# Attention context computed token-major with the softmax sums in a 129th column, then turned and gated by two engines

**Trace summary.** The page is one execution under the profiler, slowest core; times in us unless marked ns, Lnnn a source line. Parts: engine busy times, 40 slices in busy tenths (PEclk is TensorE's granted clock), DMA queues, the critical chain, the costliest instruction groups (busy, mean ns, idle before and its releaser), DMA issues.

```text
span 2991.3 us, 48811 instructions; the slowest of 8 cores (2987.5 to 2991.3 us)
## 1 busy us (share of the span) xinstructions
PE 2876.8 (96%) x14460; PEld 1356.7 (45%) x14460; DVE 1737.1 (58%) x3889; ACT 918.7 (31%) x1489; POOL 1383.3 (46%) x1506
## 2 busy tenths in 40 slices
PE   6799999999999999998999889999999999999998
PEld 5344444444444444445665534444444444444443
DVE  5865656565555556456776686565555555555533
ACT  4122222222222222344663412222222222222232
POOL 1555556555556564500201065555556565555420
PEclk8999999999999999999999999999999999999999
DMA  7242323232323230630313034223323232323133
GB/s 158 49 64 56 62 55 64 55 62 54 58 47 62 54 64 29 94 70 1 39 21 40 6 60 70 57 45 59 61 55 62 57 62 55 63 43 55 33 67 141
DMA packets 147807, 172.69 MB, mean 58 GB/s; under 512 B 61920, under 2 KB 135264, under 8 KB 139360
## 3 DMA queue, kind: packets, MB, share of 16 engines
q0 software_dynamic: 132224, 84.98, 23.1%
q10 hardware_dynamic: 14464, 81.44, 7.4%
q1 hardware_dynamic: 864, 3.15, 0.4%
HBM read 245.54 MB, written 8.91 MB: 85 GB/s over the span
## 4 chain that ended last, share of the span: by engine, by line
PE 82%; DVE 10%; issue 5%; ACT 1%; DMA 1%; ACTq 1%; DVEq 0%; POOL 0%; POOLq 0%
PE psp L616 68%; PE psb L616 7%; PE pbb L616 6%; DVE ARN L1278 2%; DVE VACC L1263 2%; DVE CTXN L1272 1%; ACTq L1131 1%; DVE VH L1265 1%; PE pbb L629 0%; DVE ARN L1420 0%; ACT QH L1105 0%; DVE VACC L1260 0%; DMA WA<-wk_t 0%; DVE VACC L1156 0%; ACTq L1128 0%
## 5 line engine op out<-in xcount | busy, mean ns | idle before, releaser
L1287 DVE SCALAR_TENSOR_TENSOR X<-psp,X 128x512 f32<-128x512 f32 x512 | 352.5, 688 | 590.9 <-PE psp L616 590.5
L1041 ACT ACTIVATE CTXH<-psb 128x512 bf16<-128x512 f32 x512 | 305.6, 597 | 1001.9 <-PE psb L616 996.2
L1041 ACT ACTIVATE EXPT<-psb 128x512 bf16<-128x512 f32 x512 | 305.4, 597 | 786.8 <-PE psb L616 784.2
L616 PE MATMUL psp<-WB,ARN 128*128 128x512 bf16 x1792 | 421.0, 381 | 12.3 <-DVE ARN L1278 7.8
L616 PE MATMUL psp<-WA,XN 128*128 128x512 bf16 (+1 forms) x2048 | 417.1, 353 | 13.9 <-DVE VACC L1263 13.7
L1263 DVE SCALAR_TENSOR_TENSOR VACC<-psp,GTM,VACC 128x128 f32<-128x128 f32 x1536 | 419.5, 341 | 2.6 <-DVE VACC L1263 1.8
L547 POOL TENSOR_TENSOR SCR<-SCR,CTXH 128x512 f32<-128x512 f32 x224 | 271.4, 1212 | 273.0 <-ACT CTXH L1041 272.0
L616 PE MATMUL psp<-ARN 128*128 128x512 bf16 x1536 | 363.2, 380 | 10.2 <-DVE VACC L1263 5.0
L1260 DVE TENSOR_SCALAR VACC<-psp,GTM 128x128 f32<-128x128 f32 x512 | 173.0, 347 | 343.8 <-PE psp L616 331.9
L547 POOL TENSOR_TENSOR SC<-SC,CTXH 128x512 f32<-128x512 f32 x224 | 264.6, 1181 | 208.2 <-ACT CTXH L1041 207.8
L616 PE MATMUL psp<-ARN,XN 128*128 128x512 bf16 x1280 | 300.7, 382 | 13.4 <-DVE VACC L1263 13.4
(11 more groups left out here) (158 smaller groups left out, 3129.2 us busy)
## 6 DMA issues: line engine op xcount, KB each, us to landing
ARN<-gsc ACTq DMA_DIRECT2D x64, 1024.0 KB, 6.2
WA<-fv POOLq DMA_DIRECT2D x96, 128.0 KB, 3.1
WB<-fo POOLq DMA_DIRECT2D x96, 128.0 KB, 3.1
ARN<-fo POOLq DMA_DIRECT2D x96, 128.0 KB, 3.1
ARN<-fv POOLq DMA_DIRECT2D x80, 128.0 KB, 3.1
WB<-fv POOLq DMA_DIRECT2D x80, 128.0 KB, 3.1
WA<-fo POOLq DMA_DIRECT2D x64, 128.0 KB, 3.1
y<-X ACTq DMA_DIRECT2D x16, 512.0 KB, 6.0
```

The lines of the kernel that those rows point to most:

```text
L616: return pe.e.matmul(out, lhsT, rhs, start=start, stop=stop, skip_group_check=True)
L1041: S.es.on(act.e.activation(ES(r), BS[r % 2], AF.Exp, scale=SCALE_FFN))
L1287: S.o_ev.on(v.scalar_tensor_tensor(x, PSB[BANK["o", n, j]], 0.5, x, ALU.mult, ALU.add))
```

**Old kernel.**

| what | value |
|---|---|
| device time, median of 3 (lowest, highest) | 3011.09 us (2992.57, 3159.92) |
| the profiled execution: time, span | 2992.87 us, 2991.3 us |
| TensorE busy (matmul) | 2876.8 us, 96% |
| TensorE weight loads | 1356.7 us, 45% |
| VectorE busy | 1737.1 us, 58% |
| ScalarE busy | 918.7 us, 31% |
| GpSimd busy | 1383.3 us, 46% |
| chain that ended last | TensorE 82%, VectorE 10%, issue 5% |
| granted TensorE clock, mean of cores | 0.99 |

**Reference program.**

```python
q = einsum('bsd,hpd->bhsp', x, q_w); k = ...            # 8 heads of 128
xv = einsum('bsd,hedp->bshep', x, v_w)                  # 8 experts per head
v = einsum('bshep,bshe->bhsp', xv, gate_v)              # top-2 gates
att = softmax(einsum('bhqp,bhkp->bhqk', q, k) * SCALE)
ctx = einsum('bhqk,bhkp->bqhp', att, v)
weighted = ctx[:, :, :, None, :] * gate_o[..., None]
out = einsum('bshep,hepd->bsd', weighted, o_w)
x = x + 0.5 * ffn(layernorm(x)); x = x + attn(layernorm(x)); x = x + 0.5 * ffn(layernorm(x))
```

**Patch.** The exponentials become the stationary operand and the values the moving one, so that the context comes out with tokens on the partitions. Each value tile has a 129th column that holds 2.0, and its result is twice the sum of the exponentials. One step of the context is four matmuls of 129 columns in place of one of 512. ScalarE copies the sums and the unscaled context out of PSUM, TensorE turns the context (four transposes) in step 1 of the next slot, ScalarE copies the turned context to CTXN, and VectorE and GpSimd each multiply two of the four parts by the gates. The scale 1/(2 sum) is one reciprocal of 4 columns and is applied in the eviction of the output groups, as a scalar of each partition. GpSimd's additions, the ones matmuls, the two activations and the float32 ones are gone. The context takes both `pbt` banks in every slot, where the slots used them in turn. The place of the gating moves from step 4 to step 1 of the slot.

```diff
-        placed = early + [(2, ("den", n - 1))] + middle + [(4, ("ctx", n - 1))] + late
+        placed = ([p for p in placed if p[0] < 1] + [(1, ("turn", n - 1))] + [p for p in placed if p[0] >= 1])
+    if n == 1:
+        placed.append((0, ("twos", 1)))
...
-        VH = sb("VH", 128, T, BF16)
+        VH = sb("VH", 128, NT * 129, BF16)
...
-            def add_exponentials(f, n, t2):
...
+            def gated_context(f, n):                      # GpSimd
+                m = SL(f, n)
+                gp.wait_ge(S.tt_ev, m + 1)
+                gp.wait_ge(S.gbc, m + 1)
+                gp.wait_ge(S.o_ps, m * 8)
+                for tl in range(2, 4):
+                    S.gctx2.on(gp.e.tensor_tensor(*gating(tl), ALU.mult))
...
-            def denominators(f, n):
-                if n >= SUMMED:
-                    return
...
-                S.dn_ps.on(mm(PSB[b], ONESF[:, :], DEN[n % 2][:, 0:512], True, True))
+            def turn_context(f, n):
+                b = BANK["turn", n]
+                m = SL(f, n)
+                pe.wait_ge(S.cs, m + 1)
+                pe.wait_bank(freed, b)
+                for tl in range(4):
+                    last = pe.e.transpose(PSB[b].bitcast(BF16)[:, tl * 128:(tl + 1) * 128],
+                                          CTXT(n)[:, tl * 128:(tl + 1) * 128], IDT[:, :])
+                S.tt_ps.on(last)
...
                 if t2 == 0:
-                    pe.wait_bank(freed, ("t", n % 2))
-                last = mm(BCTX[n % 2], VHB(h)[:, t2 * 128:(t2 + 1) * 128], ES(r), t2 == 0, t2 == NT - 1)
+                    pe.wait_bank(freed, ("t", 0))
+                    pe.wait_bank(freed, ("t", 1))
+                for tl in range(4):
+                    c0 = (tl // 2) * 512 + (tl % 2) * 129
+                    last = mm(BCTX[:, c0:c0 + 129], ES(r)[:, tl * 128:(tl + 1) * 128],
+                              VHB(h)[:, t2 * 129:(t2 + 1) * 129], t2 == 0 and tl % 2 == 0, t2 == NT - 1)
...
-                        if n >= SUMMED:
-                            add_column_sums(f, r)
...
-            def reciprocal_denominators(f, n):
...
+            def keep_context(f, n):                       # ScalarE, before the exponential of step 2
...
+                S.sums.on(act.e.copy(SUMS(n).rearrange("p (k t o) -> p k t o", k=2, o=1), ctx[:, :, :, 128:129]))
+                act.wait_ge(S.tt_ps, m - 1)
+                S.cs.on(act.e.copy(CTXT(n).rearrange("p (k t c) -> p k t c", k=2, c=128), ctx[:, :, :, 0:128]))
+
+            def keep_turned(f, n):                        # ScalarE, before the exponential of step 4
...
+                S.tt_ev.on(act.e.copy(CTXN[:, :], PSB[BANK["turn", n]].bitcast(BF16)[:, 0:512]))
...
             def gated_context(f, n):                      # VectorE
...
-                S.cs.on(v.tensor_tensor(CTXN[:, :], BCTX[n % 2], RDEN, ALU.mult))
...
+                dve.wait_ge(S.sums, m + 1)
+                S.rc.on(v.reciprocal(RC(n), SUMS(n)))
+                dve.wait_ge(S.tt_ev, m + 1)
...
-                for tl in range(4):
...
+                for tl in range(2):
+                    S.gctx.on(v.tensor_tensor(*gating(tl), ALU.mult))
...
-                S.o_ev.on(v.scalar_tensor_tensor(x, PSB[BANK["o", n, j]], 0.5, x, ALU.mult, ALU.add))
+                S.o_ev.on(v.scalar_tensor_tensor(x, PSB[BANK["o", n, j]], RC(n)[:, j // 2:j // 2 + 1], x,
+                                                 ALU.mult, ALU.add))
```

More of the change, by code:

```diff
@@ L63 @@
     "gt_ps", "gt_ev", "qk_ps", "qk_ev", "qk0_ev", "v_ps", "vacc", "vh", "s_ps", "es", "ctx_ps",
-    "den", "dn_ps", "lden", "rden", "cs", "gctx", "o_ps", "o_ev",
+    "twos", "sums", "cs", "tt_ps", "tt_ev", "rc", "gctx", "gctx2", "o_ps", "o_ev",
     "g1_ps", "g1_ev", "kp_ps", "qp_ps", "vp_ps", "gp_ps", "pq_ev", "vev",
@@ L174, in final_groups @@
         yield ("o", NSL - 2, j)
-    yield ("den", NSL - 1)
-    yield ("ctx", NSL - 1)
+    yield ("turn", NSL - 1)
     for j in range(8):
@@ L183, in bank_numbers @@
     banks = {}
[L184 to L192, removed]
+    turn = 0
+    for n, group in ([(0, g) for k in range(4) for g in prologue_groups(k)] + [(0, g) for g in lead_groups()]
+                     + [(n, g) for n in range(NSL) for _, g in slot_groups(n)]):
+        if group[0] not in ("twos", "gate", "ln"):
+            banks[group] = turn
+            turn = (turn + 1) % (4 if n < NSL - 1 else 3)
+    for group in final_groups():
+        if group[0] == "turn":
+            banks[group] = 4
+        elif group[1] == NSL - 1:
             banks[group] = 2 + group[2] % 2
-        elif group[0] not in ("ctx", "ln"):
-            banks[group] = narrow % 2
-            narrow += 1
+        else:
+            banks[group] = group[2] % 2
     return banks
@@ L207 @@
 }
-HAND_PE = ("o5 o6 o7 O0 g0 O1 k0 O2 k1 O3 t4 O4 q0 t5 O5 q1 t6 O6 t7 O7 t8 v0 t9 v1 t10 g1 t11 g2 "
+HAND_PE = ("o5 o6 T0 o7 O0 g0 O1 k0 O2 k1 O3 t4 O4 q0 t5 O5 q1 t6 O6 t7 O7 t8 v0 t9 v1 t10 g1 t11 g2 "
            "t12 t13 t14 t15 g3").split()
-HAND_DVE = ("h1 o5 o6 o7 c s8 O0 g0 s9 O1 s10 O2 s11 v2 O3 k0 p4 O4 s12 k1 p5 O5 h2 s13 p6 O6 s14 p7 O7 "
+HAND_DVE = ("h1 o5 o6 c o7 s8 O0 g0 s9 O1 s10 O2 s11 v2 O3 k0 p4 O4 s12 k1 p5 O5 h2 s13 p6 O6 s14 p7 O7 "
             "s15 v3 p8 h3 p9 p10 e0 g1 p11 e1 q0 q1 g2 p12 p13 p14 p15 g3").split()
@@ L230, in build_program @@
     inp("ident", [128, 128], BF16); inp("triu", [128, 128], BF16)
-    inp("onesb", [128, 128], BF16); inp("onesf", [128, 128], F32)
+    inp("onesb", [128, 128], BF16)
     gsc = nc.dram_tensor("gsc", [2 * 4 * 64, 512], BF16)
@@ L251, in build_program @@
         KH = sb("KH", 128, T, BF16)
-        VH = sb("VH", 128, T, BF16)
-        U1 = sb("U1", 128, T, F32)
+        VH = sb("VH", 128, NT * 129, BF16)
+        U1 = sb("U1", 128, T + 8, F32)
         EXPT = sb("EXPT", 128, 1024, BF16)
@@ L261, in build_program @@
         LNS = sb("LNS", 128, 64, F32)
+        RCS = sb("RCS", 128, 12, F32)
         IDT = sb("IDT", 128, 128, BF16)
@@ L264, in build_program @@
         ONESB = sb("ONESB", 128, 128, BF16)
-        ONESF = sb("ONESF", 128, 128, F32)
         VACC = sb("VACC", 128, 256, F32)
         CTXN = sb("CTXN", 128, 512, BF16)
+        UNIT = sb("UNIT", 128, 1, F32)
         ROUTE = sb("ROUTE", 128, 1, F32)
@@ L272, in build_program @@
             psr("psb4", 128, 512, F32)[:, :], psr("psb5", 128, 512, F32)[:, :]]
-        PBB = [psr(f"pbb{i}", 128, 1024, BF16) for i in range(2)]
+        PBT = psr("pbt", 128, 2048, BF16)
+        PBB = [PBT[:, i * 1024:(i + 1) * 1024] for i in range(2)]
         G1 = KH
@@ L433, in build_program @@
         BKT = PBB[0]
-        BST = PBB[1][:, :].bitcast(F32)
+        BST = PBB[1].bitcast(F32)
         def ES(r):
@@ L445, in NB, with norm_bank @@
         def NB(ln, i):
-            return 0 if ln == 1 and i < 4 else i % 2
+            return PSB[3].bitcast(BF16) if ln == 1 and i < 4 else PBB[i % 2]
+        def norm_bank(ln, i):
+            return 3 if ln == 1 and i < 4 else ("t", i % 2)
         GSCR = ARN[:, 0:4096].bitcast(F32)
@@ L458, in build_program, with CTXT, SUMS, RC @@
         GBC = ARN[:, 4096:8192]
-        RDEN = GOTM[:, :].bitcast(F32)
-        DEN = (SCR, SC2)
         BS = PSB[4:6]
-        BCTX = (PBB[0][:, :].bitcast(F32), PBB[1][:, :].bitcast(F32))
+        BCTX = PBT[:, :].bitcast(F32)
+        def CTXT(n):
+            return GOTM[:, (n % 2) * 512:(n % 2 + 1) * 512]
+        def SUMS(n):
+            return LNS[:, 48 + 4 * (n % 2):52 + 4 * (n % 2)]
+        def RC(n):
+            return RCS[:, 4 * (n % 3):4 * (n % 3) + 4]
+        def gating(tl):
+            c = slice(tl * 128, (tl + 1) * 128)
+            return (GCTX.rearrange("p (x t) -> p x t", x=E)[:, :, c],
+                    CTXN[:, c].rearrange("p (o t) -> p o t", o=1).to_broadcast([128, E, 128]),
+                    GBC.rearrange("p (x t) -> p x t", x=E)[:, :, c])
         def KHB(h):
-            return KH[:, :] if h % 2 == 0 else UB[:, 2048:4096]
+            return KH[:, :] if h % 2 == 0 else UB[:, 2064:4112]
         def VHB(h):
-            return VH[:, :] if h % 2 == 0 else UB[:, 0:2048]
+            return VH[:, :] if h % 2 == 0 else UB[:, 0:2064]
         def QK0(f, wi, g):
@@ L586, in pool_program @@
                     for t2 in range(NT):
-                        if t2 > 0 and n < SUMMED:
-                            add_exponentials(f, n, t2)
+                        if n > 0 and t2 == 1:
+                            gated_context(f, n - 1)
                         if n == 0 and t2 == 2:
@@ L597, in pool_program @@
                                 cast_piece(p)
+                gated_context(f, NSL - 1)
                 if f == 0:
@@ L623, in norm_tile @@
             def norm_tile(ln, i):
-                b = NB(ln, i)
                 pe.wait_ge(S.ident_in, 1)
                 pe.wait_ge(S.ln_xst, ln * NT + i + 1)
-                pe.wait_bank(freed, ("t", b))
+                pe.wait_bank(freed, norm_bank(ln, i))
                 for dc in range(ND):
```

(68 more changed lines are left out.)

37 lines of the change are left out of this document (4 added, 33 removed).

**Estimate beforehand.** TensorE, busy 96% of the span and in fixed order, was taken to bound the kernel. Net 27 us less work and 4 us from waits, about 31 in all, turn 2992 into 2961 us, range 2935 to 2995.

**Effect.** The changed kernel takes 2917.0 us (median; 2916.9 to 2918.1), 75.6 us or 2.5% less than the 2992.6 us of the kernel before. The recorded ratio is 0.970 (95% interval 0.966 to 0.975), a little lower, because it also counts executions of the kernel before of 3011 and 3014 us, which lie above the 2991 to 2993.5 us that it takes when every core is granted a TensorE clock of 0.99; all that follows compares with 2992.6 us. The predicted range of 2935 to 2995 us does not hold the time.

The account below looks back on a forecast made before the run.

Parts of the forecast that it names:

- Ones matmuls, 48 + 28 us taken away: On TensorE, removing 56 float32 ones matmuls saves 48 us and 128 column-sum matmuls of the last four slots 28 us.
- The new context step: On TensorE, 1024 context steps go from 0.216 to four times 0.062, 0.248 us each, together adding 33 us.
- The transposes: On TensorE, 256 added transposes of the context at 0.062 us each cost 16 us.
- The fear that weight loads would set the pace at 0.39 us: Context matmuls: unhidden 98 ns weight loads make a step 0.39 us, 145 us more, about 3105; slower by over 2%: 0.07.
- With GpSimd's additions gone, VectorE may run a little faster: Value evictions, mostly in the first slot: 40.5 us of TensorE waits, where little changes but VectorE may run a little faster.
- 4 us for all waits: TensorE's waits on other engines, all counted together: a gain of 4 us.
- ScalarE's copies ahead of a slot's first context: A slot's first context waits about 1 us, hidden by a 1.7 us group except in the last head's first slot.
- The waits for the gated context: TensorE waits 13.6 us for the gated context, and some of that goes.
- those for value evictions: TensorE's 40.5 us of waits for value evictions fall mostly in the first slot, where little changes.
- GpSimd's half "in time for output group 4": GpSimd's half of the gating takes an estimated 4.6 us, finishing in time for output group 4.
- The early place of the gating: VectorE's part of the gating starts earlier and is half as long, so some of 13.6 us of TensorE waits goes.

**Why the prediction was wrong: 4 us of waits that were 26, and a context step priced too high.**

The main cause of the 76 us (2992.6 to 2917.0) is TensorE work taken away, about 50 us net, and about 26 us net of waits for VectorE that went with it: GpSimd's additions no longer slow VectorE, and VectorE no longer multiplies the context. The prediction had 27 us of work and 4 us of waits, 31 in all. Two of its terms failed, by about as much: the waits, and the price of the new context step. With either one right, the sum would have come to 2940 or 2939 us, inside the range.

A slot here is one head with 512 queries, in 16 steps of 128 keys; each of the two blocks has slots 0 to 31.

**Ones matmuls, 48 + 28 us taken away.** Right. With the float32 ones matmuls of the kernel before made bfloat16 and the column sums cut to one in sixteen, and nothing else changed, 62 us of work, it took 2937.0 us, 55 less than 2992, and each slot from 1 to 27 was 0.64 to 0.67 us shorter, as the timeline says (0.86 less 0.216).

**The new context step, priced at 4 x 0.062 = 0.248 us.** This step failed: it was mis-sized by 21 us. The context step takes 0.228 us on average, 57 ns for each of the four matmuls of 129 columns with a weight load of its own, so the 1024 steps cost 12 us more and not 33. (The transposes, priced at 16 us, cost 14.) The price came from the matmuls of the gate selection, 128 columns with a weight load each. They were the right neighbour, but their 17.2 us for 256 are a mean over two clock levels, as the timeline of the kernel before shows (the first batch of 32 matmuls, a later one, and what follows each):

```profile
38.35 3.57 PE L616 MATMUL psp<-GFMH,XN 128*128 128x128 bf16 x32 [1.07 <-DVE XN L1177]
41.72 1.06 PE L629 MATMUL pbb<-IDT,VH 128*128 128x128 bf16 x8
...
48.44 1.95 PE L616 MATMUL psp<-GFMH,XN 128*128 128x128 bf16 x32 [0.50 <-DVE XN L1177]
50.22 0.61 PE L629 MATMUL pbb<-IDT,VH 128*128 128x128 bf16 x8
```

The first 32 take 3.37 us from start to start (granted clock 0.50 in that stretch, the level of 1.2 GHz), the later ones 1.78 us, 56 ns each (granted clock 1.00). The fear that weight loads would set the pace at 0.39 us did not come true: the page after has 98 ns for one load of the context, and a matmul with its load took 57 ns, so a load's duration on the page is not its pace. The Trainium skill (TensorE: Matmul & The Clock Gate, Back-to-back issue gap) gives about 81 ns for a sustained stream of 128 columns with weight loads and about 56 ns for an isolated gap; this trace has the second figure, at a granted clock of 1.00: 56 ns in the row of 32 and 57 ns in the context's rows of four. By 81 ns, as an estimate from that page, the context would have cost 98 us more than it does.

**"With GpSimd's additions gone, VectorE may run a little faster": 4 us for all waits.** This is the other step that failed. With GpSimd's additions cut from fifteen to one a slot in the kernel before, and TensorE's work left alone, it took 2951.7 us, 41 less: 15 in the first slot of both blocks, 29 in slots 1 to 27, and 3 back elsewhere. Waits for VectorE went in two places.

In slot 0 VectorE computes the value gates with instructions whose inputs lie in SBUF, in a chain, while TensorE waits for the eviction behind them. Before, then after the change:

```profile
95.10 2.63 DVE L1225 TENSOR_TENSOR ARN<-U,SC 128x512 f32<-128x512 f32 x1
97.84 1.08 DVE L1226 TENSOR_SCALAR SC<-SC 128x64 f32<-128x64 f32 x1
99.02 2.61 DVE L1227 TENSOR_TENSOR ARN<-ARN,U 128x512 f32<-128x512 f32 x1
```

```profile
96.19 0.69 DVE L1233 TENSOR_TENSOR ARN<-U,SC 128x512 f32<-128x512 f32 x1
96.99 0.20 DVE L1234 TENSOR_SCALAR SC<-SC 128x64 f32<-128x64 f32 x1
97.29 0.69 DVE L1235 TENSOR_TENSOR ARN<-ARN,U 128x512 f32<-128x512 f32 x1
```

The same instruction takes 2.63 us beside GpSimd's additions and 0.69 without (1.66 and 0.69 on average over its four executions), and TensorE's longest wait falls from 10.1 to 4.9 us. Before, then after:

```profile
105.67 6.57 PE L616 MATMUL psp<-ARN,XN 128*128 128x512 bf16 x16 [10.12 <-DVE VACC L1263]
```

```profile
101.59 5.79 PE L622 MATMUL psp<-ARN,XN 128*128 128x512 bf16 x16 [4.87 <-DVE VACC L1271]
```

Behind either wait TensorE ran slowly at first: the granted clock was 0.50 (from 105.67 to 109.00 before, from 101.59 to 104.00 after), the level of 1.2 GHz, and the 16 matmuls took 6.57 and 5.79 us where they take 3.62 at 1.00. In the second block it was 5.09 us before and 5.98 after, so over both blocks this costs the same, and the 15 us are waits and not clock. That the contention makes the long wait is shown: with all gating on VectorE the changed kernel took 2907.3 us, and with additions put back on a buffer of GpSimd's own, for which nobody waits in those slots, it took 2915.5; the wait rose to 9.7 us, and all of the difference lay in slot 0. The Trainium skill (SBUF — State Buffer, Who interferes with whom) says that a VectorE instruction with two SBUF inputs contends with a GpSimd instruction that reads SBUF, and that one with a single SBUF input outside the two-port modes does not. The trace agrees: with PSUM as one input 341 ns with and without the additions, with two SBUF inputs 1021 against 686.

In slots 1 to 27 the waits stood ahead of output groups and were short and many, together 0.33 us in some slots and 0.88 in most others, partly too short for the view of idle time. VectorE's block ahead of them (value sum, context times reciprocal, four gate parts) lasted 4.67 us in the slots that lost 0.33 and 5.64 in those that lost 0.88. It lasted 3.52 us with one addition a slot, and 3.5 to 3.7 with additions but in the changed kernel, where VectorE does not multiply the context; in both kernels those waits were gone, but for 1 or 2 us in the first. So taking the additions away was enough by itself. That the multiplication of the context would be enough by itself is likely and not shown, since the kernel that had additions and no multiplication also lacked the ones matmuls, the reciprocals and the chain of waits that led to them. Which length is still harmless between 3.7 and 4.7 us was not tried, and moving the gating earlier in the kernel before was not tried either.

**ScalarE's copies ahead of a slot's first context, hidden in nearly all slots.** Right: TensorE waits for them twice, 1.4 us in all. The waits for the gated context in view fell from 13.6 to 2.6 us and those for value evictions from 40.5 to 18.6.

**The split of the gating between VectorE and GpSimd, GpSimd's half "in time for output group 4".** GpSimd's half was foreseen at 4.6 us and takes 4.58 (293.1 us of 64 slots). What was missed is what it does to VectorE: a part of the gating rises there from 684 to 1634 ns, and the value sum ahead of it takes up to 2.04 us where it takes 0.29 alone. With all four parts on VectorE the changed kernel took 2907.3 us, 9.7 less. The split is a loss inside a change that gains.

**The early place of the gating**, which the prediction named as a gain, is none: with all parts on VectorE, step 4 in place of step 1 took 2901.4 us, 5.9 less. Slots 1 to 27 were the same, and step 1 makes slot 31 of the first block 5 us longer, because TensorE waits there for an exponential that comes late behind VectorE.

Together: -50 us of work, -15 of waits in slot 0, -30 of waits in slots 1 to 27 (these took 2149.1 us before, of which 24 are work taken away, and 2095.2 with no split), +10 for the split, +7 of waits in slots 28 to 31, nearly all in slot 31 of the first block, and +2 elsewhere. That is -76, and the spans differ by 75.9.

**What to carry to other kernels.**

Price work on an idle-looking GpSimd by what it does to VectorE: compare the same VectorE instruction where GpSimd runs and where it doesn't, and look first at those with two SBUF inputs. Where TensorE is 96% busy, short waits hide in the drain of its last matmul, as here, where 26 us of waits showed as 17 us of idle time, so count from start to start what the waits are worth before calling them small. When a change has several parts, try the part that shares an engine's path by itself: here undoing the split was worth 10 us more. And when a pace is taken from a row, read the granted clock of its stretch first: the 0.062 us here were a mean of two levels, 0.056 at the higher.

**What the runs showed of the hardware.**

- A matmul of 129 columns with a new stationary operand each time ran at 57 ns from start to start, although the page gives 98 ns for one weight load; weight loads were busy 51% of the span.
- Two multiplications on VectorE beside two on GpSimd took longer on VectorE (3.19 us) than four on VectorE alone (2.49 us).
- A small VectorE instruction of 64 columns with a scalar (SBUF to SBUF) fell from 0.64 to 0.20 us on average (one of them took 1.08) without most of GpSimd's additions, while reciprocals (542 against 545 ns) and reductions (676 against 674 ns) did not change.
- A float32 ones matmul of 512 columns held TensorE for 0.86 us, the same in bfloat16 for 0.21 us.
- After a wait of 4.9 us as after one of 10.1 us TensorE's granted clock stood at 0.50, and 16 matmuls of 512 columns took 5.8 and 6.6 us in place of 3.6.
